# Fourth block's attention as one written-out stage: norm folded in, x added in place, projections as three fp32r products, mixing in 64-column halves

**Profile.** How to read it: one execution, slowest core, us unless ns; L and a number is a source line. 1 busy time by engine, 2 the same in 40 slices (tenths; PEclk the granted TensorE clock), 3 DMA queues, 4 the chain that set the end, 5 groups by cost and what they waited for, 6 DMA issues and landing times. The chain is left out here.

```text
span 2951.7 us, 30245 instructions
## 1 busy us (share of the span) xinstructions
PE 2720.8 (92%) x12184; PEld 1937.9 (66%) x12184; DVE 1424.2 (48%) x2252; ACT 777.1 (26%) x1345; POOL 369.2 (13%) x234
## 2 busy tenths in 40 slices
PE   8999989999799999799999999689998789689999
PEld 6778767877588887444444444378887444378887
DVE  4555556555753342345444445364443454474443
ACT  4322243232411112125253535131111222231110
POOL 0000000000120000114242424220000300130000
PEclk9999999999899999899999998799999899899999
DMA  4011110110100002012121211200001001200001
GB/s 180 35 52 43 43 58 29 43 43 1 61 17 27 15 1 114 8 46 64 42 59 47 56 51 46 91 41 29 29 1 48 39 37 43 84 20 29 29 0 58
DMA packets 37824, 129.89 MB, mean 44 GB/s; under 512 B 8757, under 2 KB 8886, under 8 KB 26938
## 3 DMA queue, kind: packets, MB, share of 16 engines
q1 hardware_dynamic: 37690, 128.01, 12.8%
HBM read 82.23 MB, written 8.39 MB: 31 GB/s over the span
## 5 line engine op out<-in xcount | busy, mean ns | idle before, releaser
L1541 DVE TENSOR_REDUCE l_top<-l_slot 128x1 f32<-128x512 f32 x256 | 170.3, 679 | 189.2 <-PE l_slot L1352 188.5
L1491 ACT ACTIVATE l_weighed<-l_across 128x512 f32<-128x512 f32 (+1 forms) x320 | 182.8, 594 | 296.8 <-PE l_across L1374 293.3
L552 PE MATMUL l_wide<-l_key_map,l_norm 128*128 128x260 f32 x1024 | 237.4, 385 | 2.7 <-ACT l_norm L707 2.3
L552 PEld LDWEIGHTS l_wide<-l_key_map,l_norm 128*128 128x128 f32 x1024 | 193.5, 192 | 32.7 <-ACT l_norm L707 2.7
L1374 PE MATMUL l_across<-l_q_stack,l_k_stack 99*128 99x512 f32 (+1 forms) x320 | 185.1, 583 | 12.4 <-ACT l_weighed L1491 9.5
L1222 POOL TENSOR_TENSOR l_paired<-l_weighed 128x2048 f32<-128x2048 f32 x32 | 145.6, 4549 | 393.5 <-ACT l_weighed L1491 333.9
L886 DVE TENSOR_TENSOR x<-l_added,x 128x512 f32<-128x512 f32 x128 | 87.3, 688 | 81.9 <-PE l_added L131 61.9
L1352 PE MATMUL l_slot<-l_k_stack,l_q_stack 97*128 97x512 f32 x256 | 111.3, 436 | 14.1 <-DMA l_k_stack<-l_k_parts 5.9
L1374 PEld LDWEIGHTS l_across<-l_q_stack,l_k_stack 99*128 99x128 f32 (+1 forms) x320 | 58.6, 185 | 97.0 <-issue 61.6
L129 PE MATMUL l_added<-l_value_map_hi,l_probs_T_hi 128*128 128x512 f32 x256 | 112.4, 439 | 6.4 <-DVE x L886 2.4
L2060 ACT ACTIVATE l2m_hidden<-l2m_up,columns 128x512 f32<-128x512 f32 x64 | 44.2, 692 | 270.7 <-PE l2m_up L131 264.6
(11 more groups left out here) (356 smaller groups left out, 5896.2 us busy)
## 6 DMA issues: line engine op xcount, KB each, us to landing
l_k_stack<-l_k_parts SPq DMA_DIRECT2D x192, 72.0 KB, 2.0
l_q_stack<-l_q_parts SPq DMA_DIRECT2D x192, 64.0 KB, 2.0
l_wk<-in_weights SPq DMA_DIRECT2D x10, 1024.0 KB, 4.8
l_wv<-in_weights SPq DMA_DIRECT2D x10, 1024.0 KB, 4.8
l_wo<-in_weights SPq DMA_DIRECT2D x10, 1024.0 KB, 4.8
l_wqT<-in_weights SPq DMA_DIRECT2D x8, 1024.0 KB, 6.9
l0m_raw<-in_weights SPq DMA_DIRECT2D x8, 1024.0 KB, 4.8
l2m_raw<-in_weights SPq DMA_DIRECT2D x8, 1024.0 KB, 5.9
```

Of the source, the lines that this page charges most:

```text
L552: last = pe.matmul(wide[:, j, 0:W], norm[:, k, at:at + P], key_map[:, k, b, :, :].rearrange("p h c -> p (h c)"), start=k == 0, stop=k == K ...
L1491: act.activation(weighed[0:height(c), (CHUNKS * g + c) % RING, j, :], across[0:height(c), use % 2, :], ACT.Exp)\
L1541: dve.tensor_reduce(top[:, t, j:j + 1], slot[:, i % 2, :], AX.X, ALU.max, negate=True).then_inc(s["top_ready"], 1)
```

**Starting point.**

| what | value |
|---|---|
| time, median of 3 runs | 2964.96 us |
| profiled execution, its own time | 2953.54 us |
| profiled execution, span | 2951.7 us |
| mean granted TensorE clock | 0.964 |
| TensorE (PE) busy | 2720.8 us, 92% |
| VectorE (DVE) busy | 1424.2 us, 48% |
| ScalarE (ACT) busy | 777.1 us, 26% |
| GpSimd (POOL) busy | 369.2 us, 13% |

**Computes.**

```python
residual = hidden_states                       # 4 x 512 x 512
x = layer_norm(hidden_states, ln1_w, ln1_b)
q = (x @ q_w + q_b).reshape(B, LQ, H, HD).transpose(0, 2, 1, 3)
k = (encoder_hidden_states @ k_w + k_b).reshape(B, LK, H, HD).transpose(0, 2, 1, 3)   # LK = 64
v = (encoder_hidden_states @ v_w + v_b).reshape(B, LK, H, HD).transpose(0, 2, 1, 3)
scores = jnp.einsum('bhqd,bhkd->bhqk', q, k) * scale
scores = jnp.where(mask, scores, mask_value)
attn = jax.nn.softmax(scores, axis=-1)
out = jnp.einsum('bhqk,bhkd->bhqd', attn, v)
out = out.transpose(0, 2, 1, 3).reshape(B, LQ, D)
out = out @ cproj_w + cproj_b
hidden = out + residual
```

**Change tried.** The two stages become one. `normalise_stage` is no longer called here; the same engines do the norm of batch b + 1 inside the attention of batch b. The loops over batches are written out, and a table numbers the uses of the two `work` and the two `turned` banks. The query and output projections split both operands into two fp32r parts and take three products. The mask enters the logits as a one-row fp32r product, the output bias enters as a product with a selecting matrix, and x is added to in place. The stationary matrix of mixing is 64 columns wide instead of 128 with zeros, and its two products go to the two halves of a bank's partitions. Values of two batches go to two halves of a bank in the same way.

```diff
-        normalise_stage(n, "l3_norm", n.x, "l3_scale", "l3_offset", "layer", 1e-5, plain=norm,
-                        preload=[*preload, preload_row])
-        l3_attention_stage(n, "l3", norm, weights, bias_row)
...
+            def project_values(two):
...
+                for k in range(KT):
                     for e in range(2):
+                        b = 2 * two + e
+                        last = pe.matmul(out[e * C:(e + 1) * C, :], n.ctx_f[:, k, b * C:(b + 1) * C], wv[:, k, :], start=k == 0, stop=k == KT - 1)
...
+            def query(b, m):
...
+                    last = product3(pe, out, (wq_hi[:, k, m * P:(m + 1) * P], wq_lo[:, k, m * P:(m + 1) * P]),
+                                    (norm_hi[:, k, :], norm_lo[:, k, :]), k == 0, k == KT - 1)
...
             def logits(b, t):
...
+                if i >= 2:
+                    pe.wait_ge(s["shifted"], i - 1)
+                for half in range(2):
+                    pe.matmul(score[:, i % 2, half * 512:(half + 1) * 512].rearrange("p (h c) -> p h c", c=C), pick[0:1, :],
+                              mask[:, b * C:(b + 1) * C].unsqueeze(1).to_broadcast([1, 512 // C, C]), start=True, stop=False)
+                    for m in (2 * half, 2 * half + 1):
+                        last = pe.matmul(score[:, i % 2, m * 4 * C:(m + 1) * 4 * C], queries[:, b % 2, m, t * P:(t + 1) * P],
+                                         keys[:, m, b, :, :].rearrange("p h c -> p (h c)"), start=False, stop=m % 2 == 1)
...
+            def mix(b, m):
+                for pair in (2 * m, 2 * m + 1):
+                    use = ("turn", b, pair)
+                    pe.wait_ge(turned_free[TURNED[use] % 2], turned_uses(use))
+                out = work_bank(("mix", b, m))
                 for half in range(2):
-                    last = pe.matmul(work[:, m % 2, :], values[:, 2 * m + half, :], probs_T[:, 2 * m + half, :],
-                                     start=half == 0, stop=half == 1)
+                    last = pe.matmul(out[2 * HD * half:2 * HD * (half + 1), :], values[:, b, 2 * m + half, :], probs_T[:, 2 * m + half, :],
+                                     start=True, stop=True)
...
+            def out_tile(b, t):
...
+                pe.matmul(out, pick[:, :], bo_parts[:, :], start=True, stop=False)
                 for m in range(GROUPS):
-                    last = pe.matmul(work[:, t % 2, :], mixed[:, m, t * P:(t + 1) * P], wo[:, m, :],
-                                     start=m == 0, stop=m == GROUPS - 1)
+                    last = product3(pe, out, (mixed_hi[:, m, t * P:(t + 1) * P], mixed_lo[:, m, t * P:(t + 1) * P]),
+                                    (wo_hi[:, m, :], wo_lo[:, m, :]), False, m == GROUPS - 1)
...
+            for b in range(B):
+                more = b + 1 < B
+                if b:
+                    turn_and_mix(b - 1)
+                else:
+                    project_values(0)
+                logits(b, 2)
+                if b:
+                    out_tile(b - 1, 0)
                 if more:
+                    turn_norm(b + 1, 0)
+                    turn_norm(b + 1, 1)
+                if b:
+                    out_tile(b - 1, 1)
+                else:
+                    project_values(1)
+                if more:
+                    turn_norm(b + 1, 2)
+                    turn_norm(b + 1, 3)
+                logits(b, 3)
+                if b:
+                    out_tile(b - 1, 2)
+                if more:
+                    query(b + 1, 0)
+                    query(b + 1, 1)
+                if b:
+                    out_tile(b - 1, 3)
+                if more:
+                    query(b + 1, 2)
+                    query(b + 1, 3)
+                    logits(b + 1, 0)
+                    logits(b + 1, 1)
+            turn_and_mix(B - 1)
             for t in range(TPB):
+                out_tile(B - 1, t)
...
+                act.activation(norm_hi[:, k, :], bank, ACT.Identity, **affine)
+                act.activation(bank, bank, ACT.Identity, **affine).then_inc(s["scaled_ready"], 1)
...
+                dve.tensor_tensor(norm_lo[:, k, :], turned[:, TURNED[use] % 2, :], norm_hi[:, k, :].bitcast(F32), ALU.subtract)\
+                    .then_inc(turned_free[TURNED[use] % 2], 1)
...
+            def shift(b, t):
...
+                link(dve.tensor_reduce(top[:, t % 2, :], scores, AX.X, ALU.max))
+                dve.tensor_tensor(probs[:, b % 2, t, :, :], scores, top[:, t % 2, :].unsqueeze(2).to_broadcast([P, H, C]),
+                                  ALU.subtract).then_inc(s["shifted"], 1)
...
+                dve.tensor_tensor(mixed_lo[:, m, :], work[:, WORK[use] % 2, :], mixed_hi[:, m, :].bitcast(F32), ALU.subtract)\
+                    .then_inc(work_free[WORK[use] % 2], 1)
...
+                dve.tensor_tensor(n.x[:, b * TPB + t, :], work[:, WORK[use] % 2, :], n.x[:, b * TPB + t, :], ALU.add)\
+                    .then_inc(work_free[WORK[use] % 2], 1)
...
-                dve.tensor_tensor(probs[:, t, :, :], score[:, u, :].rearrange("p (h c) -> p h c", h=H),
-                                  least_b[:, :].unsqueeze(1).to_broadcast([P, H, C]), ALU.add).then_inc(s["logits_read"], 1)
```

More of the change, by code:

```diff
@@ L1600, in _, with l3_uses @@
                     add_out(b)
-def l3_attention_stage(n, tag, norm, weights, bias_row):
+def l3_uses():
+    work, turned = [("key", m) for m in range(KT)], [("norm", 0, k) for k in range(KT)]
+    work += [("query", 0, m) for m in range(KT)]
+    for b in range(B):
+        if b == 0:
+            work += [("value", 0), ("value", 1)]
+        if b:
+            turned += [("turn", b - 1, pair) for pair in range(H // 2)]
+            work += [("mix", b - 1, m) for m in range(KT)]
+            work += [("out", b - 1, t) for t in range(TPB - 1)]
+        if b + 1 < B:
+            turned += [("norm", b + 1, k) for k in range(KT)]
+            work += [("query", b + 1, 0), ("query", b + 1, 1)]
+        if b:
+            work += [("out", b - 1, TPB - 1)]
+        if b + 1 < B:
+            work += [("query", b + 1, 2), ("query", b + 1, 3)]
+    turned += [("turn", B - 1, pair) for pair in range(H // 2)]
+    work += [("mix", B - 1, m) for m in range(KT)]
+    work += [("out", B - 1, t) for t in range(TPB)]
+    return {use: i for i, use in enumerate(work)}, {use: i for i, use in enumerate(turned)}
@@ L1608, in l3_attention_stage, with l3_attention @@
+def l3_attention(n):
     nc = n.nc
     SCALE = float(HD) ** -0.5
-    LEAST = -3.4028234663852886e38
     GROUPS, PAIRS = H // 4, H // 2
-    PREP = GROUPS + B
+    LOW = 32
+    WORK, TURNED = l3_uses()
     with ExitStack() as mem:
[L1614 to L1640, removed]
@@ L1641, in l3_attention_stage, with work_uses, turned_uses @@
+        work_free = [n.sem(f"l3_work_free{i}") for i in range(2)]
+        turned_free = [n.sem(f"l3_turned_free{i}") for i in range(2)]
+        def work_uses(use):
+            return WORK[use] // 2 + 1
+        def turned_uses(use):
+            return TURNED[use] // 2 + 1
         block = mem.enter_context(nc.Block())
@@ L1654, in load_values @@
[L1654 to L1675, removed]
+            sp.dma_start(wq_raw, n.block("l3_wq")).then_inc(s["wq_loaded"], 16)
+            sp.dma_start(wk, n.block("l3_wk")).then_inc(s["wk_loaded"], 16)
+            sp.dma_start(keep[:, :], n.dram["keep_l3"]).then_inc(s["keep_loaded"], 16)
+            row = n.dram["rows"][ROWS["l3_bo"]:ROWS["l3_bo"] + 1, :]
@@ L1701, in _ @@
[L1701 to L1706, removed]
-                    if m == 0:
[L1708 to L1712, removed]
+                    pe.wait_ge(work_free[i % 2], i // 2)
@@ new lines, in project_values, with turn_norm @@
+            def project_values(two):
+                if two == 0:
+                    pe.wait_ge(s["wv_loaded"], 16)
+                out = work_bank(("value", two))
+                for k in range(KT):
+                    for e in range(2):
+                        b = 2 * two + e
+                        last = pe.matmul(out[e * C:(e + 1) * C, :], n.ctx_f[:, k, b * C:(b + 1) * C], wv[:, k, :], start=k == 0, stop=k == KT - 1)
+                last.then_inc(s["work_done"], 1)
+            def turn_norm(b, k):
+                if k == 0:
+                    pe.wait_ge(s["rows_ready"], b + 1)
+                out = turned_bank(("norm", b, k))
+                for j in range(TPB):
+                    last = pe.transpose(out[:, j * P:(j + 1) * P], rows[:, j, k * P:(k + 1) * P], n.ident[:, :])
+                last.then_inc(s["turned_done"], 1)
@@ new lines, in query @@
+            def query(b, m):
+                out = work_bank(("query", b, m))
+                for k in range(KT):
+                    if m == 0:
+                        use = ("norm", b, k)
+                        pe.wait_ge(turned_free[TURNED[use] % 2], turned_uses(use))
+                        if b == 0:
+                            pe.wait_ge(s["wq_split"], k + 1)
```

(164 more changed lines are left out.)

300 lines of the change are left out of this document (142 added, 158 removed).

**Predicted.** TensorE was taken to bound most of the 290 us fourth attention, waiting for a softmax at both ends. Terms of -17, -18, -24 and -3 us gave -62, with 6 more for overlap: 2965 - 68 = 2897 us, range 2868 to 2924.

**After the run.** New time over old: 0.983, so faster.

The kernel after takes 2908.37 us (median of 4 runs, 2904.52 to 2911.92), the kernel before 2961.55 us in the same four rounds: a ratio of 0.983, 95% interval 0.9804 to 0.9856, or 53 us less. The profiled execution took 2905.99 us. First the page of the kernel after: its span, and busy time, share and instructions of each engine.

What follows compares the result with a forecast made beforehand.

Steps and rivals of the forecast that it cites:

- The norm folded in: Fourth attention's start: only the first batch's norm and first weight load stay ahead of TensorE, other norms fit beside; -17 us.
- Projections as three fp32r products: Query and output projections: 32 groups save 29 us, mask and bias products take back 48 x 0.22 = 11 us; -18 us.
- Waits: TensorE's 10 and 14 us around first and last softmax: other work fills them, one VectorE masking pass per tile goes; -24 us.
- x in place: Before the MLP: of 5.7 us that VectorE idles, the store is perhaps 3, saved by updating x in place; -3 us.
- 64-column halves: Fourth attention: two 64-column products might overlap, which no row showed; 6 us more taken off for that chance.
- The rival: VectorE's fixed order and two projection banks make TensorE wait 20 us per batch, 80 us; near 2977 us; slower given 0.03.

**Why the prediction was right, and where its terms were off.**

The forecast was 2897 us, 68 us less than the 2965 us known then, with a range of 2868 to 2924 us; measured were 2908.37 us, 53 us less. The direction and the range held. The terms did not, and that their sum came out near is luck: a term that lost 18 us instead of gaining 18 met waits that fell by more than was forecast. The chances were too sure: at a line of 2%, the forecast of 2.3% less counts as faster, to which it gave 0.94, and the measured 1.7% less as the same, to which it gave 0.03.

The main cause of the outcome is that TensorE waits less in the fourth attention: 27.0 us instead of 62.5 us of a stage that shrank from 290.3 to 238.5 us. Undoing parts shows where most of it comes from. With the order of the kernel before (all of a batch's logits after the mixing of the batch before) and its VectorE masking pass put back together, TensorE idled 47.0 us, so that 20.1 of the 35.5 us came back: the wait before the last probability transposes went from 2.8 to 9.5 us, and one of 6.6 us for row adds returned. The stage took only 4.0 us more, because the mask products were gone with it; beside the masking pass alone, the old order cost 13.6 us. Put back singly, neither part brought these two waits back. With the norm put back in a stage of its own (both sides at full precision) the stage took 10.2 us more, 4.6 of them idle time of TensorE. A wait also cost more than its length: in the kernel before, each middle batch waited 3.81 us for row adds, and the query products behind took 16.9 and 15.7 us at granted clocks of 0.82 and 0.89, where the first batch's took 14.0 at 1.00.

Point by point:

- *The norm folded in, 17 us forecast: 29 us of norm stage less 12 us, an estimate that no row backed.* The mechanism was right, the size was not: 10.2 us, and the first logits came 15.9 us earlier. The step that failed is that the later batches' norms fit beside TensorE's work. Their transposes are TensorE's own work; with the norm out of the loop, each middle batch took 1.8 us less.
- *Projections as three fp32r products, 29 us, less 11 us for mask and bias products.* This term failed and had the wrong sign. With full-precision products put back, the stage took only 5.2 us more. The arithmetic holds in the middle batches (5.1 us each); the 29 us came from reading a printed length of 3.69 us where starts are 3.4 to 3.5 us apart, against 2.7 us for the twelve. And the start, up to the first probability transposes, pays 7.5 us: TensorE waits there for the low parts of the norm (what the first fp32r part leaves over), and the granted clock is 0.82 and 0.86 where it is 1.00 at full precision. Leaving the mask products out took 16.4 us off the stage, where 32 x 0.22 = 7 us were forecast: each delays the next logits by 0.42 us and slows the group. With the mask contracted over 128 rows the half tile fell from 1.48 to 1.09 us, so most of the price is the one-row shape. The bias products take 0.42 us each in the trace, 6.7 us for 16, where 3.5 were forecast; no run left them out. Together the term came to 5.2 - 16.4 - 6.7, so 18 us lost instead of 18 us gained, with the bias products argued and not shown.
- *Waits, 24 us forecast.* Too small: TensorE's idle time in the stage fell by 35.5 us, the norm stage's part included. The last wait fell by 9.9 us. That value products fill the first softmax was no reason: with them put ahead of it (norm in a stage of its own, full precision), the stage changed by 0.3 us. Also gone are waits of 6.6 us for VectorE's keys and 8.0 us for query copies. In the kernel with the norm in a stage of its own, which keeps the keys on ScalarE, the wait for keys was 1.8 us; the order of the query copies was undone by no run, so their part is argued from the trace.
- *x in place, 3 us forecast.* VectorE's idle time ahead of the MLP fell from 5.66 to 0.92 us, 4.7 us by the trace; no run undid it.
- *64-column halves, 6 us for the chance that they overlap.* They do: mixing groups take 1.01 instead of 1.72 us, and with 128 columns and all partitions put back, for mixing and with the value products no longer alternating, the stage took 10.0 us more.

The rival, 20 us of waits on VectorE in each batch, did not happen. VectorE is busy 142 of 238 us; each middle batch leaves TensorE idle for 1.3 us, 0.8 of it for query copies.

The parts undone by runs, 10.2 + 10.0 + 5.2 us and 4.0 us for order and masking together, make 29 of the 52 us. The rest is told by the traces alone: the waits for keys and query copies, the end of the stage, less the bias products. The parts act on each other, so their sum is no exact account.

**What to carry to other kernels.**

Where two engines take turns, cutting the waits between them can be worth more than cheaper products: here three fp32r products for one full-precision product gave 5 us, the waits over 30. But don't rank kernels by idle time: with the masking pass on VectorE, TensorE idled 13 us more and the stage took 9.6 us less. Price a small product by its effect on the starts of its neighbours, not by its columns, and see whether an engine with room can do the same work: 16 VectorE passes of 1.22 us cost the stage 9.6 us less than 32 one-row products. Undo parts in pairs as well: put back singly, order and masking pass left the last wait at 3.9 and 3.1 us, and together they brought it to 9.5, near the 12.7 us of the kernel before.

**What the runs showed of the hardware.**

- Two full-precision products with 64 stationary columns each, onto the two halves of a bank's partitions, overlap: 1.01 us a pair, against 1.72 us for two with 128 columns. The 64 columns alone don't do it: in the kernel before, sixteen value products with 64 columns, all onto the same half, took 13.95 us, 0.87 us each.
- A one-row fp32r product with 512 columns between 128-row full-precision products costs 0.59 us per half tile (1.48 against 0.89); the same product over 128 rows costs 0.20 us.
- Waits of 2.3 and 3.1 us of TensorE at the start of the stage were followed by about 6 and 10 us at the lower clock level, with starts 0.42 us apart instead of 0.23. At full precision, with waits of 0.4 and 1.6 us at the same places, the granted clock stayed at 1.00. The length of the wait alone doesn't tell: in the kernel with mask products over 128 rows, a wait of 3.7 us at the second place was followed by only about 3 us at the lower level.
